# Two program blocks joined into one, with the spectral products moved into the first attention chunk

**Profiler page.** One profiled execution on the slowest core, in us unless ns is written; L12 is line 12 of the kernel. 1 busy time (PEld: TensorE's weight loads), 2 busy tenths in 40 slices (PEclk: granted clock), 3 DMA queues, 4 the chain that ended last, 5 costly groups with the idle time before them and its releaser, 6 DMA issues.

```text
span 3363.3 us, 68869 instructions
## 1 busy us (share of the span) xinstructions
PE 3259.7 (97%) x22868; PEld 2473.6 (74%) x22868; DVE 2504.9 (74%) x4425; ACT 1991.2 (59%) x3876; POOL 2019.3 (60%) x3090
## 2 busy tenths in 40 slices
PE   7999999999999699999999999999999999999997
PEld 6888888888888557777777777777777777777775
DVE  4544444454443569999999999999999999999996
ACT  2222222222222467777777777777777777777773
POOL 0000000000000279898989888988898889888896
PEclk9999999999999789999999999999999999999999
DMA  7778787877878756676667766686667666766651
GB/s 188 226 211 240 205 244 212 234 223 213 238 205 271 153 108 144 145 163 150 144 144 157 157 144 144 149 187 144 142 149 164 143 142 149 165 142 142 149 136 39
DMA packets 538311, 572.53 MB, mean 170 GB/s; under 512 B 55752, under 2 KB 354344, under 8 KB 538024
## 3 DMA queue, kind: packets, MB, share of 16 engines
q1 hardware_dynamic: 457992, 533.97, 63.7%
q10 hardware_dynamic: 79744, 34.70, 5.8%
q0 software_dynamic: 288, 0.20, 0.0%
HBM read 330.98 MB, written 203.23 MB: 159 GB/s over the span
## 4 chain that ended last, share of the span: by engine, by line
PE 30%; POOL 29%; DVE 3%; issue 2%; ACT 1%; ACTq 0%; POOLq 0%; DVEq 0%
PE ps_misc L1218 9%; POOL qk L887 5%; POOL qk L890 5%; POOL qk L898 5%; PE ps_mx L1120 4%; PE ps_sc L1142 4%; POOL ot_lo L913 3%; PE ps_os L1189 3%; POOL o_loc L906 3%; PE ps_os L1195 3%; POOL o_loc L910 2%; POOL ln_small L881 2%; PE ps_os L1176 2%; PE ps_os L1202 2%; PE ps_sc L1161 1%
## 5 line engine op out<-in xcount | busy, mean ns | idle before, releaser
L1016 DVE TENSOR_REDUCE small<-ps_mx 128x10 f32<-128x640 f32 x1024 | 803.4, 803 | 141.2 <-PE ps_mx L1120 137.3
L971 ACT ACTIVATE ps_mx<-mask 128x640 f32<-128x640 bf16 x1022 | 717.7, 711 | 121.6 <-DVE small L1016 112.3
L520 PE MATMUL po<-ht_hi,w_both 128*128 128x512 f32 x2048 | 639.5, 391 | 1.5 <-ACT ht_hi L302 1.5
L942 ACT ACTIVATE qk<-ps_sc 128x384 f32<-128x384 f32 (+1 forms) x1024 | 442.0, 460 | 331.7 <-PE ps_sc L1142 315.9
L520 PEld LDWEIGHTS po<-ht_hi,w_both 128*128 128x128 f32 x2048 | 385.7, 188 | 86.2 <-issue 4.2
L887 POOL TENSOR_SCALAR_AFFINE_SELECT qk<-qk 128x512 f32<-128x512 f32 (+1 forms) x512 | 325.0, 635 | 135.5 <-ACT qk L942 133.8
L520 PE MATMUL po<-ht_lo,w_both 128*128 128x512 f32 x1024 | 399.8, 390 | 0.0
L890 POOL TENSOR_SCALAR_AFFINE_SELECT qk<-qk 128x512 f32<-128x512 f32 x512 | 325.2, 635 | 35.0
L898 POOL TENSOR_TENSOR qk<-qk 128x256 f32<-128x256 f32 x384 | 323.4, 842 | 8.2
L524 PE MATMUL po<-w_both,ht_hi 128*128 128x512 f32 x1024 | 320.8, 390 | 0.8 <-DVE w_both L371 0.8
L955 ACT ACTIVATE v<-ps_sc 128x512 f32<-128x512 f32 x512 | 289.4, 592 | 7.3 <-PE ps_sc L1161 7.3
(11 more groups left out here) (159 smaller groups left out, 7819.6 us busy)
## 6 DMA issues: line engine op xcount, KB each, us to landing
xb<-in_L_attn_x SPq DMA_DIRECT2D x256, 256.0 KB, 6.4
w_both<-q_hi_d SPq DMA_DIRECT2D x256, 256.0 KB
q_lo_d<-o_lo SPq DMA_DIRECT2D x32, 1024.0 KB, 8.6
k_lo_d<-o_lo SPq DMA_DIRECT2D x32, 1024.0 KB, 10.1
w_both<-q_lo_d SPq DMA_DIRECT2D x128, 256.0 KB
vw<-v_d SPq DMA_DIRECT2D x128, 256.0 KB, 5.0
out<-xb SPq DMA_DIRECT2D x128, 256.0 KB, 3.0
bt<-at ACTq DMA_DIRECT2D x496, 64.0 KB, 6.0
```

Of the source, the lines that this page charges most:

```text
L520: last = nc.tensor.matmul(po[bank(o, u)][:], wa[:, k, o * P:(o + 1) * P], ha[u][:, k, :], start=start, stop=stop)
L942: nc.scalar.activation(p_loc[:, tile, 2 * hp:2 * hp + 2, lo:MW], ps_sc[n % 2][:, 0:2 * MW].rearrange("p (h n) -> p h n", h=2)[:, :, lo:MW] ...
L971: nc.scalar.activation(ps_mx[u % 2][:, :, 0:MWG], mask[:, turn:turn + 1, :].to_broadcast([P, 2, MWG]), ACT.Copy).then_inc(seeded, 1)
L1016: nc.vector.tensor_reduce(mb[s % 2][:, heads, tile, :], ps_mx[u % 2][:, :, 0:MWG].rearrange("p h (b n) -> p h b n", n=WIN), axis=AX.X, op= ...
```

**Old kernel.**

- time before, median of 3: 3366.96 us (3363.97 to 3368.71)
- the profiled execution: 3365.11 us, span 3363.3 us
- busy: TensorE, VectorE, GpSimd, ScalarE: 3259.7, 2504.9, 2019.3, 1991.2 us
- granted TensorE clock, mean: 0.988

**Task.**

```python
def layernorm(x, axis=-1, eps=1e-05):
    m = jnp.mean(x, axis=axis, keepdims=True)
    v = jnp.var(x, axis=axis, keepdims=True)
    return (x - m) / jnp.sqrt(v + eps)

def attn(x, w_qkv, w_out, b_out):          # x: (2, 8192, 512), H = 16, W = 64, Dh = 32
    qkv = (x @ w_qkv).reshape(B, N, 3, H, Dh)
    q, k, v = (qkv[:, :, 0], qkv[:, :, 1], qkv[:, :, 2])
    ...
    logits = jnp.einsum('bnqhd,bnkhd->bhnqk', qb, kn) * scale
    win = (rel >= -pad) & (rel <= pad - 1)           # 64 keys around each query
    ...
    attn_local = jax.nn.softmax(logits, axis=-1)
    out_local = jnp.einsum('bhnqk,bnkhd->bnqhd', attn_local, vn).reshape(B, N, H, Dh)
    kg, vg = k[:, ::W], v[:, ::W]                    # every 64th token, 128 of them
    lg = jnp.einsum('bnhd,bghd->bhng', q, kg) * scale
    attn_g = jax.nn.softmax(lg, axis=-1)
    out_global = jnp.einsum('bhng,bghd->bnhd', attn_g, vg)
    return (out_local + out_global).reshape(B, N, C) @ w_out + b_out

def ffn(x, w_freq_real, w_freq_imag, bias):
    w = jax.lax.complex(w_freq_real, w_freq_imag)
    y_freq = jnp.einsum('bnd,do->bno', jnp.fft.fft(x, axis=-1), w)
    return jnp.real(jnp.fft.ifft(y_freq, axis=-1)) + bias

x = x + layernorm(attn(layernorm(x), w_qkv, w_out, b_out))
x = x + layernorm(ffn(layernorm(x), w_freq_real, w_freq_imag, bias))
```

**Patch.** The two blocks become one, in which every engine runs its part of the projection and then its part of attention; buffers are no longer reserved by nested scopes but placed at addresses that a table gives (memory_map), with new waits where a place is used again. The spectral products and what ScalarE and VectorE do with them leave the projection and become items of the attention's order ("even", "odd", "odd_copy", "mirror", "m_sum", "m_hi", "m_lo"), between the scores of the first chunk; they use one PSUM bank. The queries and keys of the first two head groups are loaded ahead of the last projection chunk's stores. The reciprocal square roots are ScalarE's Ln and Exp in place of GpSimd's addition and power. The last of the three operations that join the maxima is a tensor_reduce in place of a tensor_tensor. All times of the order's table are new.

```diff
@@ project_phase, SyncE @@
+            sp.wait_ge(kg_copied, 2 * NCHUNK - 2)
+            store_globals(0)
+            sp.wait_ge(kg_stored, 32)
+            sp.wait_ge(pads, 16 * PADS)
+            sp.wait_ge(stored[1], 16 * 5 * (NCHUNK // 2 - 1))
+            sp.wait_ge(t_hi, NCHUNK * TILES)
+            sp.wait_ge(t_lo, NCHUNK * TILES)
+            for g in range(EARLY):
+                sp.wait_ge(stacks.q_made, g + 1)
+                sp.wait_ge(stacks.k_made[g], 1)
+                stacks.load(sp, 0, g)
@@ project_phase, GpSimd, ahead of the last chunk @@
+            if follow == 0:
...
+                for g in range(EARLY):
+                    stacks.make(pool, g)
@@ project_phase, TensorE: what followed the last chunk @@
-        def product(bank, left, right, a):
-            width = EVEN if right is cos else ODD
-            for k in range(KT):
-                last = nc.tensor.matmul(bank[:, 0:width], left[:, k, a * P:(a + 1) * P], right[:, k, :], start=k == 0, stop=k == KT - 1)
-            return last
-        pe.wait_ge(spec_loaded[0], 16 * 4)
-        pe.wait_ge(t_lo, NCHUNK * TILES)
-        pe.wait_ge(ev_dve, NCHUNK * NOUT)
-        for n in range(2 * KT):
-            a = n // 2
-            if n == 2:
-                pe.wait_ge(ev_act, NCHUNK * (NOUT + TILES))
-            at_least(pe, spec_sum, 3, n, -9)
-            even, odds = ((wr, wi), (wi, wr))[n % 2]
-            product(banks[2 * n % 8], even, cos, a)
-            product(banks[(2 * n + 1) % 8], odds, sin, a).then_inc(spec_mm, 1)
-        pe.wait_ge(spec_sum, 6 * KT)
-        for a in range(KT):
-            product(banks[2 * a], at, cos, a)
-            product(banks[2 * a + 1], bt, sin, a).then_inc(spec_mm, 1)
@@ project_phase, ScalarE and VectorE: what followed the last chunk @@
-        act.wait_ge(row_made, 1)
...
@@ attention_phase @@
+    SPECTRAL = {
+        "even": (-22.503, -14.059, -3.114, 3.424, 14.211, 17.539, 25.446, 31.656, 36.189, 46.745, 49.888, 57.13),
+        "odd": (-19.465, -10.623, -0.148, 4.672, 14.494, 18.878, 27.097, 33.57, 39.283, 47.211, 50.67, 58.901),
...
-        "max": (-22.973, -23.083, -15.972, -16.628, -14.326, -17.22, -14.155, -11.779),
+        "max": (-22.35, -22.581, -15.85, -16.468, -13.77, -17.933, -14.323, -11.205),
-        "loc": (1.266, 2.114, 2.835, 5.662, 1.315, 2.274, 10.719, 10.704),
+        "loc": (0.928, 3.111, 3.805, 6.491, 1.551, 3.796, 9.752, 11.597),
-        "locm": (4.658, 9.475, 5.273, 11.717),
+        "locm": (12.09, 18.298, 12.197, 9.469),
...
-        def rstd(k, c, i):
-            n = c * TILES + i + 1
-            pool.wait_ge(aggr_done[k], n)
-            pool.tensor_scalar(ve[k][:, i:i + 1], mv[k][:, i, 1:2], EPS, None, ALU.add).then_inc(ve_done[k], 1)
-            pool.wait_ge(ve_done[k], n)
-            pool.tensor_tensor(rs[k][:, i:i + 1], ve[k][:, i:i + 1], mhalf[:], ALU.pow).then_inc(rs_done[k], 1)
+            if name == "odd_copy":
+                act.wait_ge(spectral.mm, 2 * s + 2)
+                nc.scalar.activation(spectral.odd[s % 2][:, 0:ODD], ps_misc[:, EVEN:EVEN + ODD], ACT.Copy).then_inc(spectral.odd_copied, 1)
+            if name == "m_hi":
+                act.wait_ge(spectral.meant, s + 1)
+                nc.scalar.activation(spectral.wr[:, s, :], spectral.wi[:, s, :], ACT.Identity, scale=1.0 / D,
+                                     bias=spectral.m_mean[:, s:s + 1]).then_inc(spectral.scaled, 1)
+                act.wait_ge(spectral.scaled, s + 1)
+                act.wait_ge(spectral.mm, 6 * KT)
+                nc.scalar.activation(m_hi[:, s, :], spectral.wr[:, s, :], ACT.Copy).then_inc(spectral.hi_done, 1)
...
+            if name in ("rs0", "rs1", "rs2"):
+                k, n = int(name[2]), s * TILES + i + 1
+                act.wait_ge(aggr_done[k], n)
+                nc.scalar.activation(ve[k][:, i:i + 1], mv[k][:, i, 1:2], ACT.Ln, bias=eps[:]).then_inc(ve_done[k], 1)
+                act.wait_ge(ve_done[k], n)
+                nc.scalar.activation(rs[k][:, i:i + 1], ve[k][:, i:i + 1], ACT.Exp, scale=-0.5).then_inc(rs_done[k], 1)
+        def mirrored(dst, even, odd, sign):
+            plus, minus = (ALU.add, ALU.subtract) if sign > 0 else (ALU.subtract, ALU.add)
+            half = D // 2
+            nc.vector.tensor_tensor(dst[:, 1:half], even[:, 1:half], odd, plus).then_inc(spectral.summed, 1)
+            nc.vector.tensor_tensor(dst[:, half + 1:D], even[:, half - 1:0:-1], odd[:, ::-1], minus).then_inc(spectral.summed, 1)
+            nc.vector.tensor_copy(dst[:, 0:half + 1:half], even[:, 0:half + 1:half]).then_inc(spectral.summed, 1)
+            if name == "mirror":
+                dve.wait_ge(spectral.odd_copied, s + 1)
+                if s < 2 * KT:
+                    mirrored((spectral.at, spectral.bt)[s % 2][:, s // 2, :], ps_misc[:, 0:EVEN], spectral.odd[s % 2][:, 0:ODD], 1 - 2 * (s % 2))
+                else:
+                    mirrored(spectral.wi[:, s - 2 * KT, :], ps_misc[:, 0:EVEN], spectral.odd[s % 2][:, 0:ODD], -1)
...
-                nc.vector.tensor_reduce(dst[:, 0, :, :], two(0, 7), axis=AX.X, op=ALU.max).then_inc(pair_joined, 1)
-                dve.wait_ge(pair_joined, s + 1)
-                nc.vector.tensor_tensor(dst[:, 0, :, :], dst[:, 0, :, :], pairs[:, :, 4::5], ALU.max).then_inc(loc_joined, 1)
+                dve.wait_ge(glob_joined, s + 1)
+                nc.vector.tensor_reduce(pairs[:, :, BLOCKS:PAIR:BLOCKS], two(0, 7), axis=AX.X, op=ALU.max).then_inc(pair_joined, 1)
+                dve.wait_ge(pair_joined, s + 1)
+                nc.vector.tensor_reduce(dst[:, 0, :, :], two(BLOCKS - 1, BLOCKS), axis=AX.X, op=ALU.max).then_inc(loc_joined, 1)
...
+            if name in ("even", "odd"):
+                if s == 0 and name == "even":
+                    pe.wait_ge(spectral.loaded, 16 * 4)
+                    pe.wait_ge(spectral.ev_act, ALL_DONE)
+                if name == "even":
+                    at_least(pe, spectral.summed, 3 * s)
+                a, pairs = (s // 2, ((spectral.wr, spectral.wi), (spectral.wi, spectral.wr))[s % 2]) if s < 2 * KT else (s - 2 * KT, (spectral.at, spectral.bt))
+                left, right, cols = (pairs[0], spectral.cos, slice(0, EVEN)) if name == "even" else (pairs[1], spectral.sin, slice(EVEN, EVEN + ODD))
+                for k in range(KT):
+                    last = nc.tensor.matmul(ps_misc[:, cols], left[:, k, a * P:(a + 1) * P], right[:, k, :], start=k == 0, stop=k == KT - 1)
+                last.then_inc(spectral.mm, 1)
@@ memory_map, new @@
+    for name, home in (("spec_wi", "xb"), ("spec_wr", "yb"), ("wo_raw", "p_glob"), ("spec_table", "th0"), ("spec_at", "m_hi"),
+                       ("spec_bt", "m_lo"), ("spec_odd0", "bo"), ("spec_odd1", "bf"), ("one_row", "r_glob")):
+        place[name] = place[home]
@@ build @@
-        common = Common(nc, ctx)
-        stacks = Stacks(nc, ctx, common, (q_hi_d, q_lo_d, k_hi_d, k_lo_d, kg_hi_d, kg_lo_d, bias_d))
-        project_phase(nc, x, w_qkv, q_hi_d, q_lo_d, k_hi_d, k_lo_d, v_d, kg_hi_d, kg_lo_d, bias_d, ident_d, mask_d,
-                      w_real, w_imag, dft_d, w_out, common, stacks)
-        attention_phase(nc, x, v_d, b_out, b_ffn, common, stacks, out)
+        place = memory_map((nc.sbuf_base + 31) // 32 * 32)
+        sb = lambda n, s, d: nc.alloc_sbuf_tensor_at(n, s, d, offset=place[n])
...
+        first = project_phase(nc, x, w_qkv, q_hi_d, q_lo_d, k_hi_d, k_lo_d, v_d, kg_hi_d, kg_lo_d, bias_d, ident_d, mask_d,
+                              w_real, w_imag, dft_d, w_out, sb, sem, banks, stacks, spectral)
+        second = attention_phase(nc, x, v_d, b_out, b_ffn, sb, sem, (ps_mx, ps_sc, ps_misc, ps_os), stacks, spectral, out)
+        with nc.Block() as block:
+            @block.sync
+            def _(sp):
+                first[0](sp)
...
+            @block.tensor
+            def _(pe):
+                first[4](pe)
+                second[4](pe)
```

More of the change, by code:

```diff
@@ L82, in project_phase @@
 def project_phase(nc, x, w_qkv, q_hi_d, q_lo_d, k_hi_d, k_lo_d, v_d, kg_hi_d, kg_lo_d, bias_d, ident_d, mask_d,
-                  w_real, w_imag, dft_d, w_out, common, stacks):
+                  w_real, w_imag, dft_d, w_out, sb, sem, banks, stacks, spectral):
     NOUT = 2 * KT
@@ L557 @@
[L557 to L573 removed]
+    xb = [sb(f"xb{u}", [P, TILES, D], F32) for u in range(2)]
@@ new lines, in project_phase @@
+    ident = stacks.ident
+    w_hi, w_lo = sb("w_hi", [P, KT, 3 * D], F32R), sb("w_lo", [P, KT, 3 * D], F32R)
+    ht_hi, ht_lo = ([sb(f"ht_{n}{u}", [P, KT, CHUNK], F32R) for u in range(2)] for n in ("hi", "lo"))
+    o_hi, o_lo = ([sb(f"o_{n}{u}", [P, NOUT, CHUNK], F32R) for u in range(2)] for n in ("hi", "lo"))
+    o_v = [sb(f"o_v{u}", [P, TILES, D], F32) for u in range(2)]
+    kg_hi = sb("kg_hi", [P, KT, BATCH * NGLOB], F32R)
+    kg_lo = sb("kg_lo", [P, KT, BATCH * NGLOB], F32R)
+    turned = sb("turned", [P, KT, D], F32)[:].rearrange("p k (b t i) -> p (k b) t i", b=BLOCKS, t=TILES)
```

(161 more changed lines are left out.)

1742 lines of the change are left out of this document (800 added, 942 removed).

**Forecast.** TensorE, then the filling of the pipeline, was taken to bound the seam; in steady steps a nearly full TensorE waits for GpSimd's masks. Sum: 3367 - 40 (seam) - 10 (masks) = 3317 us, range 3280 to 3352.

**After the run.** New time over old: 0.9841, so faster.

The changed kernel takes 3313.72 us (3308.57 to 3315.18) against 3366.74 us (3363.97 to 3368.71): a ratio of 0.9841, 95% interval 0.9827 to 0.9855. The profiled spans are 3363.3 and 3313.4 us, 49.9 us apart. To see where they come from, four points of TensorE's timeline are put side by side: the last projection matmul, and the starts of the first, sixth and last score transposes (item "mt", one in each of the 128 steps; `ps_sc<-ident,small` before, `ps_sc<-ident,mx` after).

The account below looks back on a forecast made before the run.

Parts of the forecast that it names:

- The seam term: Where projection gives way to attention: loading the first two head groups' stacks ahead saves a net 40 us.
- the first scores start near 1072 us: At the seam: with stacks loaded ahead, the first score product comes 50 us earlier than about 1122 us.
- 12 pairs at 1.90 + 1.88 us: Spectral products at the seam: they stay, costing some 42 us of TensorE.
- The pool of idle time and lost clock: Around the seam: 18.8 + 7.2 us idle, 28 us lost to clock, 7.3 us at the block's end; about 61 us.
- The term of the steady steps: Attention's steady steps: GpSimd loses three powers with additions, and freed masks give about 10 us over 128 steps.
- The waits at the value products: Steady attention steps: TensorE waits there for GpSimd's masks, 12.1 us in 1600 us.
- room for six small operations: ScalarE in steady steps: six small activations, 1.5 us a step, can be taken from its waits for scores.
- The strongest way to the other side: ScalarE's square-root chain delays each of 128 steps by 0.5 us: 64 us outweigh the seam, 3385 us; slower 0.09.
- The joining of the maxima: Steady attention steps: the shorter joining is off the path; no gain was put on it.

**Why the total came out and two of its terms did not.**

**The main cause.** The kernel is 53 us faster (3366.7 to 3313.7 us, ratio 0.984) because a steady step of attention takes 16.54 us in place of 16.91 us: 44.8 us of the 49.9 us between the two profiles lie in 122 such steps. What shortens the step is the move of the reciprocal square roots to ScalarE together with the new order of all items; neither did it alone at the places that were run. With the roots on ScalarE in the old order the kernel took 3515 us (18.13 us a step), and 3529 us with the roots moved to fitting places there; with the new order and the roots left on GpSimd at fitting places it took 3584 us (18.78 us a step). The kernels of the old order also have the old two blocks and buffer places; the old order with the new places was not run, so a part of theirs in the step is not excluded.

**The seam term, forecast at 40 us, gave 1.5 us.** The prediction let the first scores start near 1072 us, since the stacks of two head groups are loaded ahead. That step failed. The first of these loads is issued at 1076.98 us, against 1076.91 us before, since SyncE first waits 8.2 us for the store of the global keys; those of the first head group are all issued by 1087.3 us, and the first score product comes at 1090.4 us. TensorE then waits 22.1 us for loads in three places, where the old kernel had its loads under the spectral products. So the idle time of TensorE around the seam, 1065 to 1300 us, stayed at 33.6 us (33.5 us before), although the 7.3 us that it stood idle at the end of the old first block are gone. The first transpose came 33.7 us earlier, the sixth only 1.5 us: the lead was lost in the first five steps. That the loads are what lost it is read from the traces; no run issued them earlier.

With all spectral products, copies and sums left out the first steps were 11 us shorter and the kernel took 3303 us; with a quarter of the products it took 3314 us, as with all of them. Most of the 41 us of products are thus not seen in the time, but not only because they fill waits for loads and for the chain of maxima, exponentials and masks: without any of them TensorE idled 52.4 us around the seam in place of 33.6 us, and its granted clock was 0.71 and 0.80 in the two stretches of 60 us behind 1120 us, where it was 0.90 and 0.89 with them. (The prediction's 12 pairs at 1.90 + 1.88 us add up to 45 us; its 42 us hold, as these rows overlap and a pair starts 3.45 us behind the other.) The pool of idle time and lost clock was rightly read as 61 us; what was recovered lies mostly in the clock: 0.59 and 0.78 became 0.90 and 0.89 in these two stretches, which is 0.10 x 53.5 + 0.11 x 53.5 = 11 us lost there in place of 28 us. Some 4 us of it went back in the 60 us ahead of them, where the clock fell from 0.98 to 0.87 (0.13 x 39.5 = 5 us lost in place of 1 us). From the last projection matmul to the sixth transpose the kernel went from 151.1 to 142.0 us, 9.1 us, and 7.6 us of that went to the projection.

**The projection, which the sum left out, cost 7.6 us.** Its last matmul came at 1078.3 us in place of 1070.7 us. In the changed kernel's pairs of chunks ScalarE waits for the transposing DMAs a little longer (60.3 us against 45.9 us in 29 waits between 100 and 1040 us), and every second chunk TensorE waits about 0.4 us for the part split off them. In the two kernels with the roots on GpSimd, whose address table has one entry of 32 bytes more, so that the buffers behind it lie further on, the projection ended at 1073.8 and 1072.7 us; in the others of one block at 1076.8 to 1078.3 us. Whether the addresses are the cause stays open.

**The term of the steady steps, forecast at 10 us, was 45 us.** The direction was right: TensorE waits less for GpSimd. The waits at the value products, which the prediction named, went from 12.1 to 9.5 us in 1600 us, and another 10.6 us, at the products of the window halves with the ones, went to nothing: together 0.24 us a step became 0.10 us. With all other waits TensorE's idle time fell from 0.28 to 0.10 us a step, which is half of the 0.37 us. The other half is that TensorE is busy for fewer us a step (16.63 to 16.44, from 1573.3 and 1590.3 us in 1600 us), with the same matmuls. Counted from the start of the matmul before each to its own start, the 24 matmuls of the output projection and of the folded matrix take 5.11 us a step in place of 5.41 us, while by kind the others rose or fell by 0.13 us at most (all score products together went from 3.89 to 3.86 us); that the busy time before held stalls, and that the new order feeds TensorE with fewer of them, is the likeliest reading, but was not tried by itself. The prediction priced the moved roots alone and set the new order at nothing. It also took ScalarE's waits for scores as room for six small operations; their price of 1.5 us was right (three of 290 and three of 203 ns), but the room was not there in the old order: with the roots on ScalarE at fitting places, it still waited 2.5 us a step for scores, as before, its work grew by 1.15 us a step, and the step grew by 1.4 us. Only with the new order did this wait shrink, from 233.4 us to 45.5 us in 1600 us. Such a wait belongs to the order and is not room by itself.

**How order and move belong together.** In a step of the new order GpSimd stands idle for 4.1 us (1600 - 1202.8 us in 96.7 steps); in the old order it stood idle for 1.8 us. With the roots on it, at 15.1 us of work a step, and an idle time of 3.7 us in the new order, the step of 18.8 us is made up. Freed of the roots, it works 12.4 us, and 12.4 + 4.1 is the 16.5 us of the changed kernel. On ScalarE it is the other way round: its idle time is 3.7 us a step in the old order, 3.9 us there with the roots, and only 2.4 us in the new order, so that 14.2 us of work fit into 16.5 us. Busy and idle always add up to the step; what the runs show is that GpSimd stood idle for 3.7 to 4.1 us a step in the new order, and ScalarE for 3.7 to 3.9 us in the old order, with the roots at fitting places or without them. These waits did not shrink to make room. Two places of the roots were run in either order, one of them meant for the engine, so a still better place in either order is not excluded.

**The strongest way to the other side was half seen.** The prediction named roots that stand in order ahead of exponentials and seeds on ScalarE, at 0.5 us a step. With the roots alone moved, the step grew by 1.2 us, and GpSimd, freed of them, waited for ScalarE's exponentials instead: 361 us in 1600 us with the roots at fitting places, 64 us before. (The 3385 us that the prediction gave for this case do not follow from its own terms: 3367 - 40 + 64 is 3391 us, or 3381 us with the 10 us of the masks.) In the whole change the new order avoided it. The Trainium skill, "PSUM — Partial Sum Buffer", section "Engine vs sequencer instructions", says that the queues of ScalarE, VectorE and GpSimd are strict FIFO. For GpSimd the trace agrees: with the roots on it at times meant for ScalarE, it stood at them for 750 us of 2000 us, with masks behind them that TensorE waited for, and the kernel took 4711 us.

**The joining of the maxima** was taken as off the path, and is: with the old operation (394 ns in the mean in place of 191 ns) the kernel took 3313.9 us.

**No table switch.** The roots' logarithm and the softmax's exponential come without a load between them: the trace after has one table load of 1.28 us, at the very start. The Trainium skill, "ScalarE: Activation LUTs", section "Table sets: the hidden batching unit", says that one set holds both functions; this trace agrees.

That 3313.7 us came so near the forecast of 3317 us is luck: a seam forecast 38 us too good and steady steps 35 us too poor nearly cancelled, with 4 us more at the tail.

**What to carry to other kernels.**

Where every engine runs one fixed order, do not take an engine's wait for room: move the work and then re-time the order, or the move may cost more than it frees (here +146 us for the move alone, -53 us for the whole change with its new order). When a change says that loads come earlier, look in the trace at when they are issued and at the wait in front of them, not at where they stand in the program. Follow one repeated instruction through both traces: its lead after each step separates a head start from a shorter step at once.

**What the runs showed that was not expected.**

A misplaced wait in a fixed order cost somewhat more than its own length here, and TensorE's clock fell with it. With the roots misplaced on GpSimd, GpSimd waited 1315.9 us for their statistics over the whole run, and the kernel took 1397 us longer than the changed one. The mean granted clock was 0.853, and TensorE was busy for 3719.9 us with the same 22,868 matmuls that take 3228.6 us at 0.993.

A small operation of VectorE took three times as long beside GpSimd. In the kernel with the old joining, the tensor_tensor of 16 maxima a partition took 185 to 193 ns in the 62 steps in which GpSimd ran nothing as it started, and 186 to 648 ns, median 592 ns, in the 66 steps in which GpSimd was in the middle of a mask (worked out from the starts and ends in the trace). The tensor_reduce of pairs in its place took 189 to 197 ns in all 128 steps, 95 of them started under a mask. Both read 32 values a partition, so it is not the operation itself that is slower; how the two engines come into each other's way no run shows.
